# Linear cross-attention block on 8 cores: new queue orders on ScalarE, VectorE and the loads, and the second theta product ahead of the T products

**Trace summary.** How to read it: one execution, slowest core, us unless ns; L and a number is a source line. 1 busy time by engine, 2 the same in 40 slices (tenths; PEclk the granted TensorE clock), 3 DMA queues, 4 the chain that set the end, 5 groups by cost and what they waited for, 6 DMA issues and landing times.

```text
span 64.8 us, 1035 instructions; the slowest of 8 cores (61.0 to 64.8 us)
## 1 busy us (share of the span) xinstructions
PE 55.1 (85%) x304; PEld 49.4 (76%) x304; DVE 36.5 (56%) x76; ACT 30.3 (47%) x57; POOL 1.7 (3%) x8
## 2 busy tenths in 40 slices
PE   1998969999996599791299999999999999999910
PEld 1978959999976485690399989988888888888900
DVE  1008044980899378905989498752326084566640
ACT  1835055925768658339543185138855594000000
POOL 3100000000000310000000000000000000000000
PEclk9999999999999999999975799999999999999996
DMA  0494999989899899720000000000000004455553
GB/s 0 129 215 24 225 319 340 321 301 196 231 242 205 219 252 387 297 89 3 0 0 0 0 0 10 0 0 0 0 0 0 0 0 162 162 192 224 221 214 120
DMA packets 4468, 8.58 MB, mean 132 GB/s; under 512 B 624, under 2 KB 1008, under 8 KB 4464
## 3 DMA queue, kind: packets, MB, share of 16 engines
q1 hardware_dynamic: 4464, 8.53, 46.2%
HBM read 6.43 MB, written 2.10 MB: 132 GB/s over the span
## 4 chain that ended last, share of the span: by engine, by line
PE 46%; DMA 25%; SPq 16%; issue 4%; DVE 2%; ACT 1%; ACTq 0%; DVEq 0%
PE bank L498 42%; DMA gT<-g_wT_dram 25%; SPq L185 7%; SPq L189 5%; PE bank L597 4%; SPq L181 2%; SPq L196 1%; ACT X_high L236 1%; DVE ZT L405 1%; DVE phi_sum_parts L360 1%; SPq L191 1%; DVE S_low L327 1%; ACT S_high L245 0%; PE bank L579 0%; ACT gT_high L231 0%
## 5 line engine op out<-in xcount | busy, mean ns | idle before, releaser
L505 PE MATMUL bank<-Z_high 128*128 128x390 f32 (+1 forms) x32 | 10.0, 329 | 0.9 <-DVE Z_low L327 0.6
L505 PE MATMUL bank<-Z_low,Z_high 128*128 128x390 f32 (+1 forms) x32 | 9.9, 311 | 0.0
L505 PE MATMUL bank<-Z_high,Z_low 128*128 128x390 f32 (+1 forms) x32 | 9.9, 311 | 0.0
L327 DVE TENSOR_TENSOR Z_low<-ZT,Z_high 128x512 fp32r<-128x512 f32 x8 | 5.5, 692 | 7.2 <-ACT Z_high L226 7.2
L405 DVE SCALAR_TENSOR_TENSOR ZT<-bank,scale,X 128x512 f32<-128x512 f32 (+1 forms) x9 | 6.2, 691 | 3.9 <-PE bank L498 3.9
L498 PE MATMUL bank<-phiT_high,S_high 128*128 128x256 f32 x16 | 5.5, 343 | 2.7 <-DVE S_low L327 2.7
L505 PEld LDWEIGHTS bank<-Z_high 128*128 128x128 f32 x32 | 6.2, 199 | 1.4 <-issue 1.4
L226 ACT CAST Z_high<-ZT 128x512 fp32r<-128x512 f32 x8 | 4.8, 621 | 4.8 <-DMA ZT<-ctxT_dram 4.7
L498 PE MATMUL bank<-theta_low,L_high 128*128 128x512 f32 (+1 forms) x18 | 6.6, 365 | 0.0
L498 PE MATMUL bank<-theta_high,L_low 128*128 128x512 f32 (+1 forms) x18 | 6.6, 365 | 0.0
L498 PE MATMUL bank<-theta_high,L_high 128*128 128x512 f32 (+1 forms) x18 | 6.6, 365 | 0.0
(11 more groups left out here) (81 smaller groups left out, 98.4 us busy)
## 6 DMA issues: line engine op xcount, KB each, us to landing
ZT<-ctxT_dram SPq DMA_DIRECT2D x8, 256.0 KB, 6.9
X<-x_dram SPq DMA_DIRECT2D x8, 256.0 KB, 13.3
out_dram<-ZT SPq DMA_DIRECT2D x7, 256.0 KB, 2.1
phiT<-phi_wT_dram SPq DMA_DIRECT2D x1, 512.0 KB, 9.9
thetaT<-theta_wT_dram SPq DMA_DIRECT2D x1, 512.0 KB, 10.5
gT<-g_wT_dram SPq DMA_DIRECT2D x1, 512.0 KB, 16.1
wT<-w_wT_dram SPq DMA_DIRECT2D x1, 512.0 KB, 15.5
out_dram<-ZT SPq DMA_DIRECT2D x2, 128.0 KB, 2.0
```

The costliest lines, as they stand in the source:

```text
L327: return nc.vector.tensor_tensor(dst, whole, high.bitcast(f32), ALU.subtract)
L505: mm = nc.tensor.matmul(s_bank(i), Zp[s][:, n, i, 0:P], Zp[m][:, n, S_BLOCKS[i], :], start=(n == 0 and q == 0), stop=(n == NB - 1 and q == ...
```

**Old kernel.**

| what | value |
|---|---|
| measured, median of 3 | 65.89 us (65.14 to 66.0) |
| profiled execution, slowest core (7) | span 64.8 us |
| other cores | 61.0 (core 6) to 64.7 us |
| PE busy | 55.1 us, 85% |
| DVE busy | 36.5 us, 56% |
| ACT busy | 30.3 us, 47% |
| DMA | 8.58 MB |

**Computes.**

```python
g_x     = (g_w     @ x_2 + g_b).T          # N x CI
theta_x = (theta_w @ x   + theta_b).T      # N x CI
phi_x   =  phi_w   @ x_2 + phi_b           # CI x N
W   = theta_x @ phi_x / N
y   = (W @ g_x).T
wy  = w_w @ y + w_b
out = gamma * (wy - mean) / sqrt(var + 1e-5) + beta + x
```

**Change tried.** On TensorE theta(1) moves from behind the four T products to in front of them, and the gram of Z tiles 1 to 3 starts its first pass on the high part. The theta weights are loaded, rounded and split first, and the phi weights come behind the first half of X. On ScalarE and VectorE the two copies of an S row are separate steps, and nearly all steps are put in a new order. `split_s` and `read_zsum` wait for both copies. The small arithmetic for the scales keeps its ten steps. The amount of computed work is the same.

```diff
-        PHI_W, THETA_W, G_W, W_W = range(4)
+        THETA_W, PHI_W, G_W, W_W = range(4)
...
-            load_weights(PHI_W, phi_wT)
             load_weights(THETA_W, theta_wT)
             for n in range(CB):
                 load_x(n)
+            load_weights(PHI_W, phi_wT)
...
             def round_s(i):
                 act.wait_ge(s_filled, i + 1)
+                nc.scalar.copy(s_row(Sp[HIGH], i), s_bank(i)[:, :, 0:P]).then_inc(s_rounded, 1)
+
+            def keep_s(i):
+                act.wait_ge(s_filled, i + 1)
                 nc.scalar.copy(S_full[:, OF_ROW[i], :], s_bank(i)[:, AT_IN_ROW[i], 0:P]).then_inc(s_kept, 1)
-                nc.scalar.copy(s_row(Sp[HIGH], i), s_bank(i)[:, :, 0:P]).then_inc(s_rounded, 1)
...
@@ ScalarE queue, after the Z tiles @@
-            round_weights(PHI_W)
-            round_weights(THETA_W)
-            round_x(0)
-            round_x(1)
-            round_s(0)
-            round_x(2)
-            round_x(3)
-            round_s(1)
-            round_x(4)
-            round_s(2)
-            round_mirror(0)
-            round_x(5)
-            round_s(3)
-            round_mirror(1)
-            round_weights(G_W)
-            round_x(6)
-            round_mirror(2)
-            round_theta(0)
-            round_x(7)
-            round_t(0)
...
+            round_weights(THETA_W)
+            round_s(0)
+            keep_s(0)
+            round_x(0)
+            keep_s(1)
+            round_s(1)
+            for n in range(1, 4):
+                round_x(n)
+            round_mirror(0)
+            round_s(2)
+            round_mirror(1)
+            keep_s(2)
+            keep_s(3)
+            round_weights(PHI_W)
+            round_s(3)
+            round_mirror(2)
+            for n in range(4, 7):
+                round_x(n)
+            round_t(0)
+            round_x(7)
+            round_t(1)
+            round_weights(G_W)
+            round_theta(0)
+            round_phi_sum()
+            round_t(2)
+            round_weights(W_W)
+            round_t(3)
+            shift_x(0)
+            read_phi_sum()
+            shift_x(1)
+            round_theta(1)
+            round_m(0)
+            for n in range(2, 5):
+                shift_x(n)
+            round_m(1)
...
@@ VectorE queue @@
+            split_weights(THETA_W)
+            split_x(0)
+            split_s(0)
+            split_s(1)
+            read_zsum(0)
+            split_x(1)
+            split_mirror(0)
+            split_x(2)
+            scales(7)
+            split_s(2)
+            read_zsum(1)
+            split_x(3)
+            split_weights(PHI_W)
+            split_mirror(1)
+            read_zsum(2)
+            read_zsum(3)
+            split_s(3)
+            sum_phi(0)
+            split_mirror(2)
+            split_x(4)
+            whole_t(0)
+            scales(8)
+            sum_phi(1)
+            whole_t(1)
+            split_t(0)
+            sum_phi(2)
+            scales(9)
+            whole_t(2)
+            sum_phi(3)
+            split_weights(G_W)
+            split_phi_sum()
+            whole_t(3)
+            split_t(1)
+            split_t(2)
+            scales(10)
+            split_t(3)
+            split_x(5)
+            split_x(6)
+            whole_m(0)
...
@@ TensorE queue @@
             for n in range(1, NB // 2):
+                pe.wait_ge(z_rounded, n + 1)
+                for i in range(CB):
+                    gram(n, i, [0])
                 pe.wait_ge(z_split, n + 1)
                 for i in range(CB):
-                    gram(n, i)
+                    gram(n, i, [1, 2])
...
             theta(0)
             mirror(2)
+            pe.wait_ge(mirror_split, 1)
+            theta(1)
+            pe.wait_ge(w_split, PHI_W + 1)
             for n in range(CB):
                 t_block(n)
-            theta(1)
```

More of the change, by code:

```diff
@@ L139, in xattn @@
         PASSES = ((HIGH, HIGH), (HIGH, LOW), (LOW, HIGH))
-        PHI_W, THETA_W, G_W, W_W = range(4)
-        WEIGHTS = [(phiT, phiTp, phi_loaded), (thetaT, thetaTp, theta_w_loaded),
+        THETA_W, PHI_W, G_W, W_W = range(4)
+        WEIGHTS = [(thetaT, thetaTp, theta_w_loaded), (phiT, phiTp, phi_loaded),
                    (gT, gTp, g_loaded), (wT, wTp, w_loaded)]
@@ L236, in round_x, with root_variance @@
                 nc.scalar.copy(Xp[HIGH][:, j, part], X[:, j, part]).then_inc(x_rounded, 1)
+            def root_variance():
+                act.wait_ge(var_ready, 1)
+                nc.scalar.activation(newton[:, 1, :], newton[:, 0, :], ACT.Sqrt).then_inc(rooted, 1)
             def round_s(i):
                 act.wait_ge(s_filled, i + 1)
+                nc.scalar.copy(s_row(Sp[HIGH], i), s_bank(i)[:, :, 0:P]).then_inc(s_rounded, 1)
+            def keep_s(i):
+                act.wait_ge(s_filled, i + 1)
                 nc.scalar.copy(S_full[:, OF_ROW[i], :], s_bank(i)[:, AT_IN_ROW[i], 0:P]).then_inc(s_kept, 1)
-                nc.scalar.copy(s_row(Sp[HIGH], i), s_bank(i)[:, :, 0:P]).then_inc(s_rounded, 1)
             def round_mirror(g):
@@ L256, in round_t, with round_phi_sum, read_phi_sum @@
                 nc.scalar.copy(Tp[HIGH][:, i, :], T_full[:, i, :]).then_inc(t_rounded, 1)
+            def round_phi_sum():
+                act.wait_ge(parts_step, CB)
+                nc.scalar.copy(phi_sum_p[HIGH][:, :], phi_sum_parts[:, :]).then_inc(phi_parts_rounded, 1)
+            def read_phi_sum():
+                act.wait_ge(phi_sum_filled, 1)
+                nc.scalar.copy(phi_sum_row[:, :], bank[PHI_SUM_BANK][:, 0:CI]).then_inc(phi_sum_read, 1)
             def round_m(m):
@@ L268, in shift_x @@
                 act.wait_ge(x_split, n + 1)
+                if n == 0:
+                    act.wait_ge(scales_made, 2)
                 nc.scalar.activation(X[:, j, part], X[:, j, part], ACT.Identity,
@@ L275, in _ @@
             nc.scalar.copy(ones_r[:, :], ones[:, :]).then_inc(ones_rounded, 1)
-            for n in range(2):
+            round_z(0)
+            round_z(1)
+            root_variance()
+            for n in range(2, 8):
                 round_z(n)
[L278 to L281, removed]
-            round_weights(PHI_W)
-            round_weights(THETA_W)
@@ L302, in _ @@
[L302 to L305, removed]
+            round_phi_sum()
+            round_t(2)
             round_weights(W_W)
+            round_t(3)
+            shift_x(0)
+            read_phi_sum()
+            shift_x(1)
             round_theta(1)
-            act.wait_ge(phi_sum_filled, 1)
-            nc.scalar.copy(phi_sum_row[:, :], bank[PHI_SUM_BANK][:, 0:CI]).then_inc(phi_sum_read, 1)
@@ L310, in _ @@
[L310 to L316, removed]
+            round_m(0)
+            for n in range(2, 5):
+                shift_x(n)
+            round_m(1)
             round_l(0)
             round_l(1)
-            shift_x(3)
+            shift_x(5)
+            round_theta(2)
+            shift_x(6)
             round_theta(3)
-            for n in range(CB, 2 * CB):
-                shift_x(n)
+            shift_x(7)
@@ L344, in split_s, with read_zsum @@
                 dve.wait_ge(s_rounded, i + 1)
+                dve.wait_ge(s_kept, i + 1)
+                low(s_row(Sp[LOW], i), s_bank(i)[:, :, 0:P], s_row(Sp[HIGH], i)).then_inc(s_split, 1)
+            def read_zsum(i):
+                dve.wait_ge(s_rounded, i + 1)
+                dve.wait_ge(s_kept, i + 1)
                 nc.vector.tensor_copy(zsum[:, i:i + 1], s_bank(i)[:, 0, P:P + 1]).then_inc(zsum_read, 1)
-                low(s_row(Sp[LOW], i), s_bank(i)[:, :, 0:P], s_row(Sp[HIGH], i)).then_inc(s_split, 1)
             def split_mirror(g):
@@ L407, in finish, with scales @@
                                                op0=ALU.mult, op1=ALU.add).then_inc(out_ready, 1)
+            v, root, r = (newton[:, n, :] for n in range(3))
+            def scales(step):
+                if step == 1:
+                    dve.wait_ge(params_loaded, 16)
+                    nc.vector.tensor_scalar(v, cols[:, VAR:VAR + CB], EPS, None, ALU.add).then_inc(var_ready, 1)
+                elif step == 2:
+                    nc.vector.tensor_tensor(shift[:, :], cols[:, W_B:W_B + CB], cols[:, MEAN:MEAN + CB],
+                                            ALU.subtract).then_inc(chained, 1)
+                elif step == 3:
+                    dve.wait_ge(rooted, 1)
+                    nc.vector.reciprocal(r, root).then_inc(chained, 1)
+                elif step == 4:
+                    dve.wait_ge(chained, 2)
+                    nc.vector.tensor_tensor(root, r, r, ALU.mult).then_inc(chained, 1)
+                elif step == 5:
+                    dve.wait_ge(chained, 3)
+                    nc.vector.tensor_tensor(root, root, v, ALU.mult).then_inc(chained, 1)
+                elif step == 6:
+                    dve.wait_ge(chained, 4)
+                    nc.vector.tensor_scalar(root, root, -0.5, 1.5, ALU.mult, ALU.add).then_inc(chained, 1)
```

(66 more changed lines are left out.)

**After the run.** The edit saved 4.2% of the run time.

The changed kernel takes 62.72 us (median, lowest 62.27 us) against 65.75 us for the kernel before on the same chip. The ratio is 0.9584, with a 95% interval from 0.9498 to 0.967: faster by about 4%. Some executions of either kernel were slower, with one die at a lower clock or a time over 1.5% above the kernel's fastest; the ratios leave those out, the medians do not, and times called clean are the others.

What follows compares the result with a forecast made beforehand. TensorE was taken to bound the kernel, its waits going straight into the span. Gains of 2.7, 1.5 and 1.1 us less 2.0 given back made 3.3 us less: 62.6 us, range 61.2 to 64.6.

Steps and rivals of the forecast that it cites:

- The hole ahead of T: TensorE's wait before the T products for the last mirror's split, held by the g load; all 2.7 us expected to vanish.
- The hole of about 2 us: New TensorE wait between T and M, expected because theta(1) no longer covers the chain from T; 2.0 us given back.
- The early copies of S and the load order, 1.1 us: Keeping S rows early removes about 1.4 of the mirrors' 1.7 us, less 0.3 for theta(0): 1.1 us gain.
- the 0.3 us wait for X: Cost expected at theta(0), which then waits for the split of X: 0.3 us.
- the 1.7 us of mirror waits: TensorE's mirrors waiting for kept copies of S that stand behind X roundings on ScalarE: 1.7 us.
- The clock, 1.5 us: Granted clock of 0.57 over 33 to 37 us behind the hole costs about 1.7 us; 1.5 us counted as gain.
- The way to no gain: Hole before M grows to 3.5 us from late g weights, clock falls again for 1.7 us: 65.8 us; within 2% 0.12.

**Why the prediction was right, and which step of it was not.**

**The time.** 62.6 us was forecast, 61.2 to 64.6, and 62.72 us was measured, ratio 0.9584 (0.9498 to 0.967). The main cause is the one named first: ScalarE works in program order, and the rounding of the g weights, which could start only when their load had landed (28.66 us on the slowest core), stood ahead of the rounding of the last mirror, which TensorE needed. With the g weights' rounding and split moved back alone, in a kernel otherwise as before, the time is 62.09 us, ratio 0.9562: the gain of the whole change. One step of ScalarE is enough to lose it: the changed kernel with theta(1), the second theta product, behind the T products takes 61.69 us, ratio 0.9506, and with the rounding of the g weights ahead of the last mirror besides, 65.24 to 65.93 us, ratio 1.0097. The table gives means over the eight cores of one profile each. The stretch from the start of theta(0) to the start of L leaves out what the loads do ahead of theta(0).

| kernel | theta(0) starts, us | from there to L, us | ratio |
|---|---|---|---|
| before | 22.6 | 20.9 | 1 |
| changed | 20.7 | 19.6 | 0.958 |
| before, g weights moved back alone | 21.8 | 18.2 | 0.956 |
| before, theta(1) in front of T alone | 22.0 | 18.6 | not enough times |
| before, both of these | 22.3 | 19.0 | 0.982 |
| changed, theta(1) behind T | 21.2 | 18.5 | 0.951 |
| the same, g rounding ahead of the last mirror | 21.2 | 21.5 | 1.010 |

The Trainium skill says in "Perfetto Trace Analysis", section "Tensor Engine Instruction (MATMUL, LD_WEIGHTS)", that the execution queues of ScalarE and VectorE are strictly first in, first out. The trace agrees: on the slowest core of the kernel before, ScalarE stood 2.17 us before the g weights' rounding with the mirror's data ready for the step behind it. Where it got there sooner it stood 5.04 us, for the last 3.5 us of them with that data ready.

**The hole ahead of T, 2.7 us: right in size, wrong in its cause by half.** The forecast let it vanish through two parts at once, the g weights leaving and theta(1) taking the hole's place. Either is enough: the g weights alone leave a wait of 0.2 us, theta(1) alone leaves none (62.78 and 63.11 us). Two cures of one wait do not add. The forecast also took the way from the load to TensorE as ScalarE's alone. On core 7 of the kernel before VectorE had the same order and lengthened the hole:

```profile
29.81 1.23 DVE L327 TENSOR_TENSOR gT_low<-gT,gT_high 128x1024 fp32r<-128x1024 f32 x1 [2.11 <-ACT gT_high L231]
30.95 0.48 DVE L360 SCALAR_TENSOR_TENSOR phi_sum_parts<-phiT,zsum,phi_sum_parts 128x256 f32<-128x256 f32 x1
31.34 0.42 DVE L327 TENSOR_TENSOR S_low<-bank,S_high 128x256 fp32r<-128x256 f32 x1
```

The mirror's rounding was over at 30.49 us and its split began at 31.34, behind the split of the g weights. In the changed kernel with theta(1) behind T and only the rounding of the g weights put ahead of the mirror, not their split, the way from the start of that rounding to the T products is 1.99 us on each core instead of 3.25; VectorE's order is 0.74 us of the difference, the rounding of X(6) on ScalarE the rest.

**The move of theta(1): the price was forecast, the verdict on it was missing.** The hole of about 2 us that was forecast between T and M measured 1.16 us, plus about 0.2 us inside M, where the 24 matmuls take 3.09 us (34.53 to 37.62) instead of 2.87 (39.69 to 42.56): 1.4 us, so the term was oversized by 0.6. The forecast did not draw what its own terms say: this part of the change is a loss once the g weights are out of the way. With theta(1) put back behind T the changed kernel has a ratio of 0.951 instead of 0.958, with overlapping intervals, and a stretch from theta(0) to L shorter by 1.15 us; the 1.2 us wait is gone on all cores, though one core then waits 1.4 us and another 0.3 us for the phi weights, whose later load theta(1) had covered. The other way round the intervals are apart: theta(1) in front on top of the g move takes 62.09 us to 63.7. The filler is worth more ahead of M, where T has to be made whole, rounded and split and the row sum made, than ahead of T, where little is waited for once the g weights are gone. The g weights were also moved back farther than they had to be: in the changed kernel their load had landed on each core by the time ScalarE rounded the first T block, before which it stood idle for 2.9 us, and yet they were rounded behind the second, at 31.17 us on core 7. Whether rounding them in that gap shortens the hole before M was not tried.

**The early copies of S and the load order, 1.1 us: the term does not stand by itself.** Theta(0) did start 2.1 us earlier on core 7, and the 0.3 us wait for X came as forecast. But the 1.7 us of mirror waits were those of one core in one profile: the eight cores had 0.3 to 1.8 us, and in the kernel with only the g weights moved, whose queues are the same up to there, at most 0.6. And while the g load holds the last mirror, an earlier start only lengthens the wait for it: ratio 1.0097 with theta(1) behind T and the g rounding ahead of the last mirror, although its way behind the load is 1.26 us shorter. With the mirror free, the part is what separates 0.951 from 0.956, or 61.69 from 62.09 us, about 0.4 us, with overlapping intervals; L starts 0.4 us earlier in the mean over the cores. The step that failed is adding this term at full size to the others.

**The clock, 1.5 us: right for one core, oversized for the kernel.** In the profiled run before, three cores fell toward the lower level, 1.2 GHz, behind the hole: core 7, with a longest wait of 2.4 us, was granted 0.57 from 33 to 37 us, cores 0 and 4, with waits of 2.5 and 2.8 us, 0.72 from 30 to 36 us and 0.66 from 31 to 36 us. On core 7 the 27 matmuls behind the hole took 4.79 us, against 3.24 at the 0.12 us each that they take at full clock: 1.5 us, as counted. The other five, with waits of 1.6 to 1.8 us, kept full speed from 30 to 41 us. Since the kernel is timed by its slowest core, and core 1 at full clock took 63.9 us against 64.8 on core 7, no more than 0.9 us of that execution's span could come back through the clock alone. In the kernel after no core's mean clock is below 0.995. The Trainium skill, "TensorE: Matmul & The Clock Gate", section "Wait — 56ns, not 53.3ns?", has back-to-back matmuls start every columns / 1.2 GHz while the array is cold, which for 256 columns is an estimate of 213 ns; the trace has 0.21 us from one T matmul to the next at the low level. For a warm array the same section gives columns / 2.4 GHz plus 2.5 ns, an estimate of 109 ns; the trace has 0.12 us at full clock, and the measurement decides.

**The sum, and why it still came out.** 2.7 + 1.5 + 1.1 - 2.0 = 3.3 us was read from core 7. On core 7 L came 4.9 us earlier, of which 0.8 us went again behind it, with SyncE's wait for the last store at 2.5 us instead of 1.6. Over all cores L came 3.2 us earlier, 1.9 of them ahead of theta(0) and 1.3 behind, and 3.0 us were measured. The terms fit that less well. The hole was 2.7 us on core 7 and 2.2 in the mean over the cores, the clock could give at most 0.9 of its 1.5, and the loss from theta(1) was 1.4 instead of 2.0. The 1.9 us ahead of theta(0) are more than the early term, but some of them came with the loads: the kernel with only the g weights moved starts theta(0) 0.7 us earlier too, with the same queues up to there. That these errors cancelled was luck.

**The way to no gain**, a hole of 3.5 us before M with the clock down again at 65.8 us, did not happen: the wait before the row sum was 1.2 us on all eight cores, and the clock stayed up.

**What to carry to other kernels.**

An in-order engine should meet a late load only after the last step that another engine waits for: look for idle time of a helper engine that ends in a DMA, and then at what stands right behind it in that engine's queue. Look also at the engine that takes over from it: here VectorE had the same order and added to the wait. When two changes fill or remove the same wait, test each alone; here either was enough, and the second took its work from a place where it covered something else. Size terms over all cores rather than on the slowest, since that one carries its own accidents of load times and clock, and the next slowest core limits what removing them can bring.

**What the runs showed beyond that.**

- The same program runs with quite different load arrivals on the eight cores: in the kernel before ScalarE waits for the g load on each, and its rounding starts between 26.32 and 28.66 us. Theta(0) starts between 21.66 and 23.49 us there, and between 20.02 and 21.29 us after.
- The clock does not fall behind every hole: in the changed kernel with theta(1) behind T and the g rounding ahead of the last mirror, core 4 waits 3.0 us for the last mirror and core 5 2.8 us, and both have a mean clock of 1.000, while core 7 waits 2.7 us and has 0.973, and core 0 waits 2.3 us and has 0.964. What separates them was not tried.
- In the profiled executions of the changed kernel and of the experiments, the time is 1.5 to 1.6 us above the span of the slowest core: 62.27 and 60.7, 62.09 and 60.5, 65.24 and 63.7 us.
- The changed kernel with only the g weights put ahead of the mirror again, theta(1) staying in front, was not tried.
